# Head attention in another order of its halves, with batch 1's entry between the first of them

## The chip, the cores and the metric

The kernel runs on the eight cores of one Trainium2 chip. Each core does the same work on its own two batch entries ("batch 0" and "batch 1" below, 128 tokens of 256 features each); nothing passes between cores. The time is the device time of the slowest core in microseconds, the median of several runs. A core has TensorE (PE in the profile, its weight loads PEld), VectorE (DVE), ScalarE (ACT), GpSimd (POOL) and SyncE (SP, which only issues transfers). Every engine runs its own list of instructions in order, and the lists wait for each other by semaphores.

## What is computed

One decoder layer with three parts, each added to its input and followed by a layer norm: grouped attention with rotary positions, a head attention in which every head group attends both to the tokens and to a context, and a mixture of experts. The change concerns the second:

```python
ln_out = _ln(hidden_states, ln_w, ln_b)
q  = _ln(_fp8_linear(ln_out, wq,  wq_scale,  q_in_scale),  qln_w, qln_b)
k  = _ln(_fp8_linear(ln_out, wk,  wk_scale,  k_in_scale),  kln_w, kln_b)
v  =     _fp8_linear(ln_out, wv,  wv_scale,  v_in_scale)
core = _gqa(q, k, v)
qx = _ln(_fp8_linear(ln_out, wqx, wqx_scale, qx_in_scale), qxln_w, qxln_b)
kx, vx = split(cond @ w_kv_x.T);  kx = _ln(kx, kxln_w, kxln_b)
xout = _gqa(qx, kx, vx)
catq = _div_clamp_fp8(concatenate([core, xout]), proj_smooth)
return (catq @ wproj.T) * (proj_in_scale * proj_w_scale)
```

`_fp8_linear` divides its input by a scale per feature, clamps it, rounds it to bfloat16 and then to 8-bit floating point, and multiplies. There are 8 head groups of 128 features with two query heads each.

## The kernel before

**Stages.** Stage A is the first attention, stage L the way into head attention ("entry"), stage B head attention, stage C the experts. `build` writes each engine's list by hand as a sequence of calls of the stages' functions; that order and the semaphores decide everything.

**The entry, per batch.** At the end of A, VectorE adds the out product to the residual (`end_a`, L436), takes moments (L438, L169), GpSimd makes the root (L164, L166), VectorE normalises (L173), takes moments again (`first_norm`) and normalises a second time to z (`second_norm`, the L173 that writes sb_z). TensorE transposes z (L722), ScalarE applies the weight and bias of the norm in two activations of 128 x 128 (`affine`, L729). There are four *kinds* of input (for q, qx, k, v), each with its own division scale. `rounds` on VectorE multiplies by the reciprocals of the four scales (two operations, L745), then rounds with five operations over all kinds, 1024 wide (L637, L638, L639, L749, L750). Each result is stored as a high part by ScalarE (`highs`, L737, eight activations) and a low part by VectorE (`lows`, L757, eight operations), since TensorE multiplies both.

**Head attention.** The 8 groups are 4 *pairs*. A *half* is the self or the cross attention of a pair for a batch: 16 halves, even ones self, odd ones cross. Two halves of the same pair and batch are a *unit*. The order before is: pair = h // 4, batch = h // 2 % 2, that is halves 0 and 1 of batch 0, 2 and 3 of batch 1, then the next pair. Per half H: TensorE projects q and kv three halves ahead (`project_q`, `project_kv`, L1074 and L1075 from x, L1092 to L1094 from the context for odd halves); VectorE takes moments of them (`moments`, L957, L961); GpSimd makes the roots (L838 to L841); ScalarE normalises q (`norm_q`, L896), keeps v and the turned q and k (L902, L907, L910); VectorE normalises k (`norm_k`, L968); TensorE makes scores (L1120); VectorE takes maxima (L975), ScalarE exponentials (L917), VectorE the reciprocal of the sums (L980), GpSimd multiplies (`weights`, L846), TensorE turns the weights and multiplies by v (L1128, L1135), VectorE scales the result (L985). Once a unit, five VectorE operations round it (L637 to L639, L997, L1000), and TensorE makes the out product.

**Weights.** Each pair has projection weights w8 (loaded into sb_w by GpSimd, L806), out-product weights wp (L809) and context weights, which SyncE loads as sb_wc_raw (L684) and which ScalarE (high part, L889) and GpSimd (low part, L829) split. There are two buffers of each, so pair 2's go in place of pair 0's. GpSimd also loads `sel` for the experts (L1269, 2560 KB) within half 4. Banks: z of batch 0 is transposed into bank 0, of batch 1 into bank 7.

## Time and profile before

| | |
|---|---|
| median of 3 runs | 297.85 us (297.85 to 297.95) |
| the profiled execution | 297.02 us, of which its slowest core spans 295.2 us |
| spans of the eight cores | 293.8 to 295.2 us |
| busy share of the span | PE 81%, DVE 70%, ACT 61%, POOL 53% |
| chain that ended last, by engine | PE 49%, DVE 26%, ACT 11%, POOL 8% |

A row of the timeline gives the start in microseconds of the span, the length, the engine and the line of the program, the operation with its tiles (written tile first), and, in brackets, for how long the engine had been idle and what ended that. A following "x8" is a run of eight such instructions whose busy time is summed. A window gives the busy time of every engine and the clock that TensorE was granted, 1.00 being 2.4 GHz and 0.50 being 1.2 GHz.

Stage A ends near 57 us, the entry overlaps it and ends for batch 0 near 62; the last out product of head attention starts at 185.27 us, and the experts fill the rest.

### The profile page before, as it was taken

The page shows a single profiled execution, that of the slowest core. Times are in us where ns is not written, and L with a number is a line of the kernel's source. Part 1 is how long each engine was busy: PE and PEld are TensorE (multiplying, and loading weights), DVE is VectorE, ACT ScalarE, POOL GpSimd, SP SyncE. Part 2 cuts the span into 40 slices and gives each one's busy share as a digit, 9 for nine tenths or more (in the row PEclk, how much of TensorE's full clock was granted, in tenths as well). Part 3 has the DMA queues.
Part 4 walks back from the last instruction along what each step waited for, and adds up shares of the span by engine and source line. Part 5 has one row for each costly group of instructions (what it writes and reads, how often), then busy time and mean ns, then how long its engine had stood idle before and what let it go on. Part 6 is the DMA issues. An engine that isn't in the chain of part 4 may idle for free.

```text
span 295.2 us, 4939 instructions; the slowest of 8 cores (293.8 to 295.2 us)
## 1 busy us (share of the span) xinstructions
...
## 2 busy tenths in 40 slices
...
GB/s 100 145 125 193 95 0 0 71 38 250 234 268 1 215 0 233 149 189 62 13 0 2 71 1 53 61 48 192 191 154 162 107 171 194 173 168 49 0 2 37
DMA packets 11148, 31.13 MB, mean 105 GB/s; under 512 B 2545, under 2 KB 4338, under 8 KB 10482
## 3 DMA queue, kind: packets, MB, share of 16 engines
...
q10 hardware_dynamic: 546, 0.27, 0.3%
...
## 4 chain that ended last, share of the span: by engine, by line
PE 49%; DVE 26%; ACT 11%; POOL 8%; issue 4%; DMA 1%; POOLq 0%; ACTq 0%; DVEq 0%
PE bank L1494 7%; PE bank L1495 7%; PE bank L1496 7%; ACT sb_probs L264 4%; POOL sb_b_probs L846 3%; PE bank L1511 3%; PE bank L1120 3%; PE bank L1513 3%; PE bank L1512 3%; PE bank L1135 3%; DVE sb_b_st L957 3%; ACT sb_b_probs L917 2%; DVE sb_b_magic L638 2%; PE bank L1145 2%; PE bank L1128 2%
## 5 line engine op out<-in xcount | busy, mean ns | idle before, releaser
L1288 POOL TENSOR_TENSOR sb_e_wl<-sb_e_raw,sb_e_wh 128x768 fp32r<-128x768 f32 x37 | 68.8, 1864 | 24.5 <-ACT sb_e_wh L1304 24.5
L1494 PE MATMUL bank<-sb_x_h,sb_e_wh 128*128 128x256 f32 x160 | 46.0, 287 | 0.0
L1495 PE MATMUL bank<-sb_x_h,sb_e_wl 128*128 128x256 f32 x160 | 45.7, 286 | 0.0
L1496 PE MATMUL bank<-sb_x_l,sb_e_wh 128*128 128x256 f32 x160 | 45.6, 285 | 0.0
L1342 ACT ACTIVATE sb_e_hid_h<-bank 128x256 fp32r<-128x256 f32 x40 | 15.4, 384 | 33.4 <-DVE bank L1436 31.2
L1304 ACT ACTIVATE sb_e_wh<-sb_e_raw 128x768 fp32r<-128x768 f32 x40 | 33.7, 845 | 0.0
L1494 PEld LDWEIGHTS bank<-sb_x_h,sb_e_wh 128*128 128x128 f32 x160 | 31.2, 195 | 0.0
L1496 PEld LDWEIGHTS bank<-sb_x_l,sb_e_wh 128*128 128x128 f32 x160 | 31.1, 195 | 0.0
L1495 PEld LDWEIGHTS bank<-sb_x_h,sb_e_wl 128*128 128x128 f32 x160 | 31.1, 195 | 0.0
L846 POOL TENSOR_TENSOR sb_b_probs<-sb_b_probs,sb_b_precip 128x512 f32<-128x512 f32 x16 | 19.7, 1229 | 20.7 <-DVE sb_b_precip L980 20.7
L1438 DVE TENSOR_TENSOR sb_e_hid_l<-bank,sb_e_hid_h 128x256 fp32r<-128x256 f32 x40 | 17.0, 425 | 19.5 <-ACT sb_e_hid_h L1342 19.5
L164 POOL TENSOR_SCALAR sb_ln_veps<-sb_ln_mv 128x1 f32<-128x1 f32 x8 | 3.1, 382 | 50.0 <-DVE sb_ln_mv L169 49.9
L1074 PE MATMUL bank<-sb_w,sb_xq_h 128*128 128x512 f32 (+1 forms) x64 | 24.5, 395 | 4.5 <-DVE sb_xq_l L757 4.5
L917 ACT ACTIVATE sb_b_probs<-bank,sb_b_negmax 128x128 f32<-128x128 f32 x64 | 22.6, 368 | 7.6 <-DVE sb_b_negmax L975 7.6
L896 ACT ACTIVATE sb_normed<-bank,sb_b_nbias,sb_b_nrstd 128x128 f32<-128x128 f32 x64 | 24.2, 476 | 4.1 <-POOL sb_b_nbias L841 4.1
L1436 DVE TENSOR_TENSOR bank<-sb_e_gated,bank 128x256 f32<-128x256 f32 x40 | 17.1, 427 | 11.2 <-PE bank L1503 11.1
L1385 DVE TENSOR_TENSOR sb_e_gated<-sb_e_sg,bank 128x256 f32<-128x256 f32 x40 | 16.8, 421 | 9.9 <-PE bank L1496 7.1
L1511 PE MATMUL bank<-sb_e_wh,sb_e_hid_h 128*128 128x256 f32 x80 | 22.8, 285 | 0.8 <-DVE sb_e_hid_l L1438 0.8
L957 DVE BATCH_NORM_STATS2 sb_b_st<-bank 128x6 f32<-128x128 f32 x96 | 21.0, 283 | 3.0 <-PE bank L1075 2.1
L1513 PE MATMUL bank<-sb_e_wh,sb_e_hid_l 128*128 128x256 f32 x80 | 22.7, 283 | 0.0
L1075 PE MATMUL bank<-sb_w,sb_xq_l 128*128 128x512 f32 (+1 forms) x64 | 22.6, 369 | 0.0
L1512 PE MATMUL bank<-sb_e_wl,sb_e_hid_h 128*128 128x256 f32 x80 | 22.5, 282 | 0.0
...
## 6 DMA issues: line engine op xcount, KB each, us to landing
...
sb_w<-w_pairs POOLq DMA_DIRECT2D x4, 1536.0 KB, 8.9
sb_sel<-sel POOLq DMA_DIRECT2D x1, 2560.0 KB, 11.7
...
```

What stands on the lines that cost most here:

```text
L846: pool.tensor_tensor(probs[:, s], probs[:, s], ap_bcast(precip[:, s], 2, P), ALU.mult).then_inc(p_ready, 1)
L917: ins = act.activation(probs[:, s, i, :], bank_s[s][:, i * P:(i + 1) * P], ACT.Exp, bias=negmax[:, s, i:i + 1], accum_out=psum_[:, s, i:i ...
L957: ins = dve.bn_stats(st[:, s, i, :], src)
L1074: pe.matmul(out, e.x_h[:, b, kind, c, :], w8[gp % 2][:, c, cols], start=(c == 0), stop=False)
L1288: pool.tensor_tensor(w_l[k][:], e.raw[t % RAWS][:], w_h[k][:].bitcast(F32), ALU.subtract).then_inc(w_ready, 1)
L1304: act.activation(w_h[k][:], e.raw[t % RAWS][:], ACT.Copy).then_inc(w_high, 1)
L1494: pe.matmul(bank[:, 0:NT], w_h[k][:, col], e.x_h[:, c, :], start=(c == 0), stop=False)
L1495: pe.matmul(bank[:, 0:NT], w_l[k][:, col], e.x_h[:, c, :], start=False, stop=False)
L1496: mm = pe.matmul(bank[:, 0:NT], w_h[k][:, col], e.x_l[:, c, :], start=False, stop=(c == KC - 1))
L1511: pe.matmul(out, hid_h[p][:, own(b)], wd_h, start=(t == 0), stop=False)
L1512: pe.matmul(out, hid_h[p][:, own(b)], wd_l, start=False, stop=False)
L1513: mm = pe.matmul(out, hid_l[p][:, own(b)], wd_h, start=False, stop=(t == TILES - 1))
```

## The change

- The half order: halves 0 to 3 are pairs 0 and 1 of batch 0, halves 4 to 7 pairs 0 and 1 of batch 1, halves 8 to 11 pairs 2 and 3 of batch 0, halves 12 to 15 of batch 1. Batch 1's entry is needed by the projection of half 4 and not of half 2, and moves between the work of halves 0 to 2 on each engine.
- The entry is done in three parts: (Q), (K, V), (QX). ScalarE divides in the same activation that applies weight and bias (`divide`, eight activations a batch, with `y_scale` and `y_bias` made by two more VectorE operations in `set_up`); `affine` and the two multiplications L745 are gone. The five rounding operations run once a part, 256, 512 and 256 wide.
- Batch 0's entry comes earlier: VectorE adds its residual and takes its moments ahead of a low part of attention (`low(1, 6)`), TensorE transposes its z (now into bank 1) between the products of attention; the rest of batch 1's attention comes behind the first projections.
- Pair 0's context weights are split by GpSimd alone during attention; w8 and wp of pair 1 are loaded before the end of attention (`early_done`). The buffers of w_o and b_o move for this. The parts of pair 2 are split two halves later (high parts in halves 3 and 4, low in 4 and 5), pair 3's where they were; w8 is loaded in halves 3 and 5 (before 2 and 6), wp in 10 and 12 (before 8 and 12).

VectorE from the sums of half 0 (L980) to those of half 1, before: moments of half 2 in banks 0 and 2 (L957, L961), normalised k (L968), maxima (L975), moments of half 3, the scaled result (L985).

```order
L980 RECIPROCAL sb_b_precip<-sb_b_psum 128x4
L957 BN_STATS sb_b_st<-bank0 128x6 x4
L957 BN_STATS sb_b_st<-bank2 128x6 x2
L961 BN_AGGR sb_b_mv<-sb_b_st 128x2 x6
L968 TENSOR_SCALAR sb_normed<-bank2,sb_b_mv,sb_b_nrstd 128x128 x2
L975 TENSOR_REDUCE sb_b_negmax<-bank7 128x4
L957 BN_STATS sb_b_st<-bank1 128x6 x4
L957 BN_STATS sb_b_st<-bank3 128x6 x2
L961 BN_AGGR sb_b_mv<-sb_b_st 128x2 x6
L985 TENSOR_TENSOR sb_b_y0<-bank6,sb_smooth_r 128x512
L980 RECIPROCAL sb_b_precip<-sb_b_psum 128x4
```

VectorE from the sums of half 0 to the maxima of half 1, after (L1041 is the reciprocal of the sums, L672 to L674, L791 and L792 the rounding, L1018 and L1022 moments, L1029 normalised k, L1036 maxima).

```order
L1041 RECIPROCAL sb_b_precip<-sb_b_psum 128x4
L672 TENSOR_SCALAR sb_l_y<-sb_l_y 128x512
L673 TENSOR_SCALAR sb_l_magic<-sb_l_y 128x512
L674 TENSOR_SCALAR sb_l_magic<-sb_l_magic 128x512
L791 TENSOR_TENSOR sb_l_total<-sb_l_y,sb_l_magic 128x512
L792 TENSOR_TENSOR sb_xq<-sb_l_total,sb_l_magic 128x512
L1018 BN_STATS sb_b_st<-bank0 128x6 x4
L1018 BN_STATS sb_b_st<-bank2 128x6 x2
L1022 BN_AGGR sb_b_mv<-sb_b_st 128x2 x6
L1029 TENSOR_SCALAR sb_normed<-bank2,sb_b_mv,sb_b_nrstd 128x128 x2
L1036 TENSOR_REDUCE sb_b_negmax<-bank7 128x4
```

Between the sums of half 0 and the moments of half 2 five operations of the rounding of (K, V) of batch 1 have moved in.

VectorE from the scaled result of half 0 (L1046) to the moments of half 4, after; before, the sums of half 1 (the last row of the first piece) are followed by those moments at once.

```order
L1046 TENSOR_TENSOR sb_b_y0<-bank6,sb_smooth_r 128x512
L799 SCALAR_TENSOR_TENSOR sb_xq_l<-sb_xq,sb_fold,sb_xq_h 128x128 x4
L1041 RECIPROCAL sb_b_precip<-sb_b_psum 128x4
L672 TENSOR_SCALAR sb_l_y<-sb_l_y 128x256
L673 TENSOR_SCALAR sb_l_magic<-sb_l_y 128x256
L674 TENSOR_SCALAR sb_l_magic<-sb_l_magic 128x256
L791 TENSOR_TENSOR sb_l_total<-sb_l_y,sb_l_magic 128x256
L792 TENSOR_TENSOR sb_xq<-sb_l_total,sb_l_magic 128x256
L1018 BN_STATS sb_b_st<-bank0 128x6 x4
```

The low parts of (K, V) stand ahead of the sums of half 1, and the rounding of QX right behind them.

ScalarE from the turned k of half 0 (L910) to that of half 1, before: high parts of batch 1 (L737), exponentials (L917), normalised q (L896), v (L902), turned q and k (L907, L910).

```order
L910 ACTIVATE sb_kTb<-bank5,sb_norm_b,sb_norm_w 128x256
L737 ACTIVATE sb_xq_h<-sb_xq,sb_fold 128x128 x8
L917 ACTIVATE sb_b_probs,sb_b_psum<-bank6,sb_b_negmax 128x128 x4
L896 ACTIVATE sb_normed<-bank1,sb_b_nbias,sb_b_nrstd 128x128 x4
L902 ACTIVATE sb_vv1<-bank3 128x256
L907 ACTIVATE sb_qTb<-bank4,sb_norm_b,sb_norm_w 128x512
L910 ACTIVATE sb_kTb<-bank5,sb_norm_b,sb_norm_w 128x256
```

The same stretch, after (L963 the turned k, L775 `divide`, L970 exponentials, L949 normalised q).

```order
L963 ACTIVATE sb_kTb<-bank5,sb_norm_b,sb_norm_w 128x256
L775 ACTIVATE sb_l_y<-bank7,sb_y_bias,sb_y_scale 128x128 x2
L970 ACTIVATE sb_b_probs,sb_b_psum<-bank6,sb_b_negmax 128x128 x4
L949 ACTIVATE sb_normed<-bank1,sb_b_nbias,sb_b_nrstd 128x128 x4
L955 ACTIVATE sb_vv1<-bank3 128x256
L775 ACTIVATE sb_l_y<-bank7,sb_y_bias,sb_y_scale 128x128 x6
L960 ACTIVATE sb_qTb<-bank4,sb_norm_b,sb_norm_w 128x512
L963 ACTIVATE sb_kTb<-bank5,sb_norm_b,sb_norm_w 128x256
```

Two pieces of `divide` for Q now stand ahead of the exponentials of half 0, and six for (K, V) and QX between v and the turned q of half 1; the eight high parts are gone from here.

The diff, cut to its core:

```diff
 gpsimd
             A.gpsimd(pool, L.split_context)
             B.load_first(pool)
+            B.split_first_pair(pool)
+            B.load_rest(pool)
             L.gpsimd(pool, 0)
-            B.first_low(pool)
-            L.gpsimd(pool, 1)
-            B.gpsimd(pool, C.load_sel)
+            B.gpsimd(pool, lambda pool: L.gpsimd(pool, 1), C.load_sel)
 scalar
-            end_a = A.scalar(act, lambda act: B.split_pair(act, 0))
-            L.affine(act, 0)
-            end_a()
-            L.highs(act, 0)
-            L.affine(act, 1)
+            L.divide(act, 0, first)
+            L.divide(act, 0, second)
+            end_a(0)
+            L.highs(act, 0, first)
+            L.highs(act, 0, second)
+            L.divide(act, 0, third)
+            end_a(1)
+            L.highs(act, 0, third)
             B.split_pair(act, 1)
-            B.scalar(act, lambda act: L.highs(act, 1), C.split_first)
+            B.scalar(act, {
+                (0, "exps"): lambda: L.divide(act, 1, first),
+                (0, "keep_v"): lambda: L.divide(act, 1, second),
+                (0, "keep_qk"): lambda: L.divide(act, 1, third),
+                (0, "end"): lambda: L.highs(act, 1, first),
+                (1, "keep_p"): lambda: L.highs(act, 1, second),
+                (1, "end"): lambda: L.highs(act, 1, third),
+            }, C.split_first)
 vector
+            end_a = A.vector(dve, L.set_up, lambda dve: norm.moments(dve, stats, 0), lambda dve: L.first_norm(dve, 0))
             L.second_norm(dve, 0)
+            L.rounds(dve, 0, first)
+            L.rounds(dve, 0, second)
+            L.lows(dve, 0, first)
             end_a(0)
-            L.rounds(dve, 0)
-            end_a(1)
...
+            L.lows(dve, 0, second)
+            L.rounds(dve, 0, third)
+
+            def behind_first_moments():
+                L.lows(dve, 0, third)
+                end_a(1)
+                norm.moments(dve, stats, 1)
+
+            B.vector(dve, {
+                (0, "moments"): behind_first_moments,
+                (0, "norm_k"): lambda: L.first_norm(dve, 1),
+                (1, "moments"): lambda: L.second_norm(dve, 1),
+                (1, "norm_k"): lambda: L.rounds(dve, 1, first),
+                (0, "sums"): lambda: L.rounds(dve, 1, second),
+                (1, "maxima"): lambda: L.lows(dve, 1, first),
+                (0, "scaled"): lambda: L.lows(dve, 1, second),
+                (1, "sums"): lambda: L.rounds(dve, 1, third),
+                (2, "maxima"): lambda: L.lows(dve, 1, third),
+            }, lambda dve, part: C.enter(dve, 0, part))
 tensor
-            end_a = A.tensor(pe)
-            L.tensor(pe, 0)
-            end_a()
-            B.tensor(pe, lambda pe: L.tensor(pe, 1), C.end_of_b)
+            end_a = A.tensor(pe, lambda pe: L.tensor(pe, 0))
+            B.tensor(pe, {
+                (0, "project_q"): lambda: end_a(0),
+                (0, "project_kv"): lambda: end_a(1),
+                (0, "scores"): lambda: L.tensor(pe, 1),
+            }, C.end_of_b)
...
+                if n == 6 and b >= 1:
+                    residual(b - 1)
+                    summed(dve)
                 low(b, n)
                 if n == 3 and b >= 1:
                     normalise(b - 1)
                 if n == 6 and b >= 1:
-                    residual(b - 1)
+                    turned_low(dve)
...
+    def early_done(eng):
+        eng.wait_ge(k_spread, NB)
+        eng.wait_ge(stackT_ready, 3 * NB)
+        eng.wait_ge(y_ready, NB - 1)
...
+    bank_z = (banks[1], banks[7])
+    PARTS = ((Q,), (K_, V_), (QX,))
...
+        for t, w in ((e.y_scale, e.ln_wb[:, 0]), (e.y_bias, e.ln_wb[:, 1])):
+            dve.tensor_tensor(t[:], e.in_recip[:], ap_bcast(w, 1, KINDS), ALU.mult)
...
-    def affine(act, b):
+    def divide(act, b, part):
         act.wait_ge(zT_ready, b + 1)
         act.wait_ge(set_up_done, 1)
...
+        if b >= 1:
+            act.wait_ge(xq_ready, parts_until(b - 1, part))
+        for kind in part:
+            for c in range(KC):
+                ins = act.activation(e.y[:, kind, c, :], bank_z[b][:, c * P:(c + 1) * P], ACT.Identity,
+                                     bias=e.y_bias[:, kind, c:c + 1], scale=e.y_scale[:, kind, c:c + 1])
+        ins.then_inc(y_divided, 1)
...
-    def rounds(dve, b):
+    def rounds(dve, b, part):
...
-        for c in range(KC):
-            ins = dve.tensor_tensor(e.y[:, :, c, :], ap_bcast(e.lnT[:, c, b * T:(b + 1) * T], 1, KINDS),
-                                    ap_bcast(e.in_recip[:, :, c], 2, T), ALU.mult)
-        link(ins)
+        dve.wait_ge(y_divided, parts_until(b, part))
...
-    pair = lambda h: h // (2 * NB)
-    batch = lambda h: h // 2 % NB
+    pair = lambda h: h // (4 * NB) * 2 + h // 2 % 2
+    batch = lambda h: h // 4 % NB
...
     def load_rest(pool):
-        pool.wait_ge(a_done, NB)
+        a_early_done(pool)
...
-    highs_at = {4 * gp - 7 + c: (gp, c) for gp in range(2, PAIRS) for c in range(KC)}
-    lows_at = {4 * gp - 6 + c: (gp, c) for gp in range(2, PAIRS) for c in range(KC)}
-    loads_w8_at = {4 * gp - 6: gp for gp in range(2, PAIRS)}
-    loads_wp_at = {4 * gp: gp for gp in range(2, PAIRS)}
+    highs_at = {2 * gp - 1 + c: (gp, c) for gp in range(2, PAIRS) for c in range(KC)}
+    lows_at = {2 * gp + c: (gp, c) for gp in range(2, PAIRS) for c in range(KC)}
+    loads_w8_at = {2 * gp - 1: gp for gp in range(2, PAIRS)}
+    loads_wp_at = {2 * gp + 6: gp for gp in range(2, PAIRS)}
...
         roots(0)
-        for c in range(KC):
-            split_low(pool, 1, c)
+        meanwhile(pool)
+        split_low(pool, 1, 0)
         roots(1)
...
             weights(H)
             if H == 0:
+                split_low(pool, 1, 1)
                 roots(2)
...
+    def split_first_pair(pool):
+        pool.wait_ge(e.wc_loaded[0], 16)
         for c in range(KC):
-            split_low(pool, 0, c)
+            pool.tensor_copy(wc_h[0][:, c], e.wc_raw[0][:, c]).then_inc(wc_first, 1)
...
```

## Rows read from the trace of the kernel before

**Rows 1.** Windows: length, busy PE, PEld, DVE, ACT, POOL, granted clock, DMA share, GB/s

```profile
65.00:71.00 6.00, 2.36 (x12) 1.64 (x12) 5.70 (x14) 3.15 (x8) 5.10 (x6) 1.00 0.93 269
71.40:80.70 9.30, 6.88 (x25) 5.84 (x26) 6.49 (x31) 7.00 (x24) 3.69 (x6) 0.50 0.91 219
81.40:94.30 12.90, 11.44 (x71) 9.79 (x71) 7.76 (x34) 10.36 (x34) 7.09 (x13) 0.99 0.43 148
```

**Rows 2.** Timeline of the way in: start, length, engine, line, operation, [idle before <-releaser]

```profile
44.10 1.13 PE L568 MATMUL bank<-sb_w_o,sb_aT 128*128 128x256 f32 x4 [0.25 <-ACT sb_aT L284]
...
46.95 0.41 DVE L436 TENSOR_TENSOR sb_xres<-sb_xres,bank 128x256 f32<-128x256 f32 x1
...
51.75 2.53 POOL L829 TENSOR_TENSOR sb_wc_l<-sb_wc_raw,sb_wc_h 128x512 fp32r<-128x512 f32 x2
...
51.81 1.35 DVE L173 TENSOR_SCALAR sb_z<-sb_xres,sb_ln_mv,sb_ln_rstd 128x256 f32<-128x256 f32 x1 [0.98 <-POOL sb_ln_rstd L166]
...
53.69 0.81 ACT L729 ACTIVATE sb_lnT<-bank,sb_ln_wb 128x128 f32<-128x128 f32 x2 [1.46 <-PE bank L722]
...
60.34 0.76 PE L1074 MATMUL bank<-sb_w,sb_xq_h 128*128 128x512 f32 x1 [3.10 <-DVE sb_xq_l L757]
```

**Rows 3.** Timeline of batch 1's entry and the first scores, 65 to 84 us

```profile
65.00 0.51 DVE L961 BATCH_NORM_AGGREGATE sb_b_mv<-sb_b_st 128x2 f32<-128x6 f32 x6
...
68.35 0.69 DVE L749 TENSOR_TENSOR sb_l_total<-sb_l_y,sb_l_magic 128x1024 bf16<-128x1024 bf16 x1
...
69.07 2.94 POOL L829 TENSOR_TENSOR sb_wc_l<-sb_wc_raw,sb_wc_h 128x512 fp32r<-128x512 f32 x2
...
69.08 1.79 DVE L750 TENSOR_TENSOR sb_xq<-sb_l_total,sb_l_magic 128x1024 bf16<-128x1024 bf16 x1
...
73.11 2.08 PE L1120 MATMUL bank<-sb_kTb,sb_qTb 128*128 128x128 f32 x8 [0.85 <-ACT sb_kTb L910]
...
75.83 2.18 DVE L757 SCALAR_TENSOR_TENSOR sb_xq_l<-sb_xq,sb_fold,sb_xq_h 128x128 fp32r<-128x128 bf16 x8
...
82.61 1.06 PE L1120 MATMUL bank<-sb_kTb,sb_qTb 128*128 128x128 f32 x8
```

**Rows 4.** Timeline, VectorE alone, 80 to 95 us: idle time and its releasers

```profile
80.90 0.51 DVE L961 BATCH_NORM_AGGREGATE sb_b_mv<-sb_b_st 128x2 f32<-128x6 f32 x6
...
83.79 0.73 DVE L968 TENSOR_SCALAR sb_normed<-bank,sb_b_mv,sb_b_nrstd 128x128 f32<-128x128 f32 x2 [2.38 <-POOL sb_b_nbias L841]
...
88.60 1.46 DVE L957 BATCH_NORM_STATS2 sb_b_st<-bank 128x6 f32<-128x128 f32 x6 [0.82 <-PE bank L1075]
...
92.04 0.69 DVE L975 TENSOR_REDUCE sb_b_negmax<-bank 128x4 f32<-128x512 f32 x1 [0.83 <-PE bank L1120]
...
94.31 0.18 DVE L980 RECIPROCAL sb_b_precip<-sb_b_psum 128x4 f32<-128x4 f32 x1 [0.65 <-ACT sb_b_probs L917]
```

**Rows 5.** Groups of one shape: operation, tiles, count | busy us, mean ns | idle

```profile
L638 DVE TENSOR_SCALAR sb_b_magic<-sb_b_y 128x512 uint16<-128x512 uint16 x2 | 0.6, 294 | 0.1
...
L997 DVE TENSOR_TENSOR sb_b_total<-sb_b_y,sb_b_magic 128x512 bf16<-128x512 bf16 x2 | 0.8, 425 | 0.1
...
L698 DVE TENSOR_TENSOR sb_fold<-sb_in_scale,sb_w_scale 128x8 f32<-128x8 f32 x1 | 0.2, 166 | 0.0
```

**Rows 6.** Timeline, GpSimd's weights (L846) of halves 2, 4, 6 and 8

```profile
94.56 1.04 POOL L846 TENSOR_TENSOR sb_b_probs<-sb_b_probs,sb_b_precip 128x512 f32<-128x512 f32 x1 [1.61 <-DVE sb_b_precip L980]
...
108.06 1.49 POOL L846 TENSOR_TENSOR sb_b_probs<-sb_b_probs,sb_b_precip 128x512 f32<-128x512 f32 x1
...
120.63 1.40 POOL L846 TENSOR_TENSOR sb_b_probs<-sb_b_probs,sb_b_precip 128x512 f32<-128x512 f32 x1 [0.64 <-DVE sb_b_precip L980]
...
133.94 1.49 POOL L846 TENSOR_TENSOR sb_b_probs<-sb_b_probs,sb_b_precip 128x512 f32<-128x512 f32 x1
```

**Rows 7.** DMA issues: transfer, count, KB each, median us from issue to landing

```profile
sb_w<-w_pairs POOLq DMA_DIRECT2D x4, 1536.0 KB, 8.9
...
sb_sel<-sel POOLq DMA_DIRECT2D x1, 2560.0 KB, 11.7
```

More of the change, by code:

```diff
@@ L625 @@
 KINDS = 4
+Q, K_, V_, QX = range(KINDS)
 FP8_MAX = 448.0
@@ L750, in rounds, with lows @@
         dve.tensor_tensor(flat(e.xq[:, b]), flat(e.total[:]), flat(e.magic[:]), ALU.subtract).then_inc(xq_ready, 1)
-    def lows(dve, b, kinds=range(KINDS)):
-        dve.wait_ge(xq_ready, b + 1)
-        for kind in kinds:
+    def lows(dve, b, part):
+        dve.wait_ge(xq_ready, parts_until(b, part))
+        for kind in part:
             dve.wait_ge(x_high, KINDS * b + kind + 1)
```

138 lines of the change are left out of this document (76 added, 62 removed).

## The prediction

> **What bounds the kernel now.** I read the windows of busy time first. Between 65 and 71 us TensorE is busy 2.36 us of 6.0 and VectorE 5.70; between 71.4 and 80.7 TensorE is granted half its clock (0.50, the 1.2 GHz level) and no engine is full; between 81.4 and 94.3 TensorE has 11.44 of 12.9 at 0.99 and VectorE 7.76 [rows 1]. So the way into head attention is a chain of waits, and only the halves after it are near an engine's limit. Next I read the timeline of that way in. TensorE's first projection of head attention starts at 60.34 after an idle 3.10 that ends with VectorE's low parts [rows 2], and batch 1's entry stands on VectorE between the first moments (they end at 65.00 + 0.51 = 65.51) and the first scores at 73.11 [rows 3]. Last I read VectorE's idle time behind it: 2.38, 0.82, 0.83 and 0.65 us [rows 4]. The change takes batch 1's entry out of the first place and puts it into the second. So two things count: the lead that batch 0 wins, and what the inserted pieces cost VectorE before the sums of half 2 (94.31 [rows 4]). From there the old and the new kernel have nearly the same work per half.
>
> **The lead.** Two more small operations stand in the set-up, 0.17 us each [rows 5], with ScalarE waiting near them: between 0 and 0.33, I take 0.15, since ScalarE's wait covers part. Batch 0's residual starts at 46.95, though the out product that it reads ends at 44.10 + 1.13 = 45.23; z itself takes 1.35 us to 53.16, started just after a GpSimd L829 (51.75, two in 2.53) [rows 2]. In the new order the residual and its moments stand ahead of the low part they waited behind, and L829 of pair 0 is done long before, in attention. Residual from 45.3, statistics, GpSimd's root, normalisation, a second round of both and z give 50.1: 3.0 earlier. From z the steps are the transpose and ScalarE's two `divide` pieces of Q (0.81 for two, the row of the old `affine`, 53.69 [rows 2]), then the rounding. A rounding is three one-input and two two-input operations: 0.294 and 0.425 at 512 wide [rows 5], so 3 x 0.294 + 2 x 0.425 = 1.73 for (K, V), 1.88 with the gaps between operations. At 256 wide I take 0.23 and 0.29 (the step from 512 to 1024, about 0.13 and 0.27, halved and subtracted): 1.27, or 1.41 with gaps. Lows cost 2.18 / 8 each [rows 3], 0.6 a kind with gaps. 50.1 + 1.4 + 1.41 + 1.88 + 0.6 and about 1.1 of hand-overs, batch 1's end of attention among them, is 56.5 for the first projection, against 60.34 [rows 2]. First moments then end at 62.0 instead of 65.5 and first scores start at 67.9 instead of 73.1, 5.2 us early, since the rounding of batch 1 with its operation of 1.79 [rows 3] is no longer ahead of them.
>
> **Where it is spent.** `divide` makes eight activations of one batch where `affine` made two: 8 x 0.405 = 3.2 against 0.81 on ScalarE [rows 2]; VectorE loses the two multiplications (1.3) but pays 1.41 + 1.88 + 1.41 = 4.7 for a rounding in three parts. On ScalarE the (K, V) pieces of batch 1 stand behind the exponentials of half 0 and norm_q of half 1: by my walk from 73.65 to 75.2. VectorE, done with sums of half 0 at about 73.4, waits 1.85 us for them, then rounds (K, V) from 75.2 to 77.6, 0.5 of it blocked by a split of GpSimd, and only then takes the moments of half 2. These end at 79.4, against 80.90 + 0.51 = 81.41 [rows 4]: **2.0 of the lead of 5.2 is left**. The QX pieces of `divide` and the later `keep_qk` of half 1 are at no cost, because VectorE then waits for GpSimd's roots of half 2 (2.38 in the old trace [rows 4]); without that cover they would be worth their 0.81.
>
> Behind those roots VectorE has new work until the sums of half 2: lows Q 0.6, lows (K, V) 1.15, rounding QX 1.41, lows QX 0.6, together 3.76. The rounding of QX stands right behind the sums of half 1, which release GpSimd's weights L846. How this goes is seen at 69.07: L829 begins, VectorE's L750 begins 0.01 later and takes 1.79, where its sister L749 took 0.69 just before [rows 3]. L846 takes some 1.04 us, so I add 0.9: 4.65. (The Trainium skill, "SBUF — State Buffer", section "Who interferes with whom", says that VectorE and GpSimd share a port pair, that whoever issues first holds it for its whole instruction and the other fully blocks. The 1.79 of L750 agrees, and the rule speaks against this placing; without it the sum would come out 0.9 lower.) Idle time to absorb it in that stretch: 0.82 + 0.83 + 0.65 = 2.30 [rows 4]; the 2.38 ahead of norm_k stays, as the pieces stand behind it. So 4.65 - 2.0 - 2.3 = **+0.35 us** at the weights of half 2 (94.56 [rows 6]).
>
> **What only moves.** The high and low parts of pair 2's context weights go from halves 1 to 3 into halves 3 to 5. Two halves that hold such lows take 108.06 - 94.56 = 13.50 and 133.94 - 120.63 = 13.31; two halves without take 120.63 - 108.06 = 12.57 [rows 6]. So the move gives some 0.75 in halves 2 and 3 and takes 0.74 in halves 4 and 5: nothing in the sum, and pair 3's stay in place. The half order itself costs nothing, each half doing the same work. w8 of pair 1 is now asked for while attention still runs and is in early. SP's raw expert tiles wait some 4 us longer, far ahead of use. The split of pair 0 fits GpSimd's long idle in attention; its end-of-attention and out product on TensorE are in time already.
>
> **Sum.** 0.35 on the span of the profiled run (295.2 to 295.55), so 297.02 becomes 297.4 there. That run lies 0.83 below the median of 297.85, and the difference is carried over: 297.85 + 0.35 = **298.2**.
>
> **Rivals.**
> 1. *The lead is kept.* VectorE's idle in the window of 81.4 to 94.3 is 12.9 - 7.76 = 5.1 us [rows 1], more than the 4.65 to be put in. If TensorE and ScalarE let VectorE use it all, through the earlier scores, or the blocking isn't met, the 2.0 us stay: 295.85. Against it: the largest piece of that idle, 2.38, lies ahead of the pieces, and the maxima that ScalarE's exponentials wait for stand behind them.
> 2. *TensorE falls to its low level ahead of the first scores* (slower). It was busy 2.36 of 6.0 between 65 and 71, and then the clock was 0.50 up to 80.7 [rows 1]. Scores took 2.08 there and 1.06 at the high level at 82.61 [rows 3]. In the new kernel the stretch between the second projection and the first scores (about 65 to 68) is as thin, but shorter; my walk takes the high level. If the level is 0.50 at the first scores, exponentials, `divide` of (K, V) and moments of half 2 come 1.0 later, half of the lead of 2.0 is gone and the sum is 299.2. It decides if scores of half 0 take above 1.5 us. For it: TensorE already waited in the stretch before. Against: it takes only the two turns of half 0 to fill it.
> 3. *The weights of pair 3 come late.* sel is 2560 KB, 11.7 us to landing; a w8 1536 KB, 8.9 [rows 7]. w8 of pair 3 is now asked for after half 5 (near 115.5), one half sooner, but sel, asked near 109, still moves to about 121. If queued behind it at the same rate, it lands 1536 / 2560 x 11.7 = 7.0 later, at 128; the projection of half 10 wants it near 126.5, estimated from the weights of half 6 at 120.63 and half of 13.31 [rows 6]. Price between 0 and 1.7, nearer to 0 if they share the queues; as a rival 1.7, which makes 299.9.
> 4. *The change doesn't do what it says*: the lead isn't won, because z is late, say. Then the pieces still cost and it ends as in rival 2 or above; I count it there.
>
> **How the numbers follow.** About 0.2%, 0.6 us, is what a measurement of this kernel can tell from no change. Forecast 0.38 (297.2 to 299.0 by itself, from the 0.9 of blocking and from 0.8 of unsure hand-overs): 0.05 of it faster, 0.24 the same, 0.09 slower. The kept lead 0.32, all but 0.01 faster. The low clock 0.20, of which 0.03 the same. The late weights 0.10, slower. Faster 0.36, same 0.28, slower 0.36. The range reaches from the kept lead, 295.8, to the late weights at 300.0.
>
> **What would show it.** Right: z(0) near 50, first projection near 56.5, first scores near 68, moments of half 2 ended near 79.4, the rounding of QX of batch 1 at over 2 us beside an L846, sums of half 2 within 0.5 of 94.3, the pair of halves 4 and 5 longer than that of 2 and 3. A kept lead shows as sums of half 2 at 92.5 and every later half so much sooner. A low clock shows as 0.50 at the first scores; late weights as TensorE idle in half 7, ended by a DMA. The forecast is wrong at its root if VectorE isn't what the weights of half 2 wait for: if its idle ahead of those sums stays above 1 us.

## The result and the profile after

The changed kernel takes **299.79 us** (median of 5 runs) against 297.85 us: the ratio is 1.0062, 95% interval 1.0040 to 1.0084. It is slower by more than a measurement of this kernel leaves unsure. One of the five, 311.5 us, was slow, with the four cores of one die granted a clock of 0.78 to 0.86, and does not count in the ratio. The time lies inside the predicted range, near its upper end; the likeliest case, 298.2 us and no change to be told, was not what happened.

Spans and granted clocks of three cores of the profiled run, from the view of all cores:

```profile
core 1: 295.4 us, clock 0.945
...
core 3: 298.0 us, clock 0.933
...
core 6: 297.6 us, clock 0.939
```

Before, the cores lay within 293.8 to 295.2 us; now they lie within 295.2 to 298.0. A kernel's time is that of its slowest core, and the cores have come apart. That is the first thing to explain.

The way in on core 3, the slowest, in the timeline (lines are those of the changed program: L461 residual, the L200 of sb_z the second normalisation, L1144 projection, L1022 end of moments, L1190 scores, L672 and L791 rounding, L891 GpSimd's weights, L1029 normalised k, L1018 moments, L1046 scaled result, L1041 reciprocal of the sums):

```profile
45.06 0.42 DVE L461 TENSOR_TENSOR sb_xres<-sb_xres,bank 128x256 f32<-128x256 f32 x1
...
49.90 0.42 DVE L200 TENSOR_SCALAR sb_z<-sb_xres,sb_ln_mv,sb_ln_rstd 128x256 f32<-128x256 f32 x1 [0.40 <-POOL sb_ln_rstd L193]
...
57.20 0.76 PE L1144 MATMUL bank<-sb_w,sb_xq_h 128*128 128x512 f32 x1 [1.59 <-DVE sb_xq_l L799]
...
61.56 0.51 DVE L1022 BATCH_NORM_AGGREGATE sb_b_mv<-sb_b_st 128x2 f32<-128x6 f32 x6
...
68.28 1.16 PE L1190 MATMUL bank<-sb_kTb,sb_qTb 128*128 128x128 f32 x8 [1.10 <-ACT sb_kTb L963]
...
74.99 0.89 DVE L672 TENSOR_SCALAR sb_l_y<-sb_l_y 128x512 bf16<-128x512 bf16 x1 [1.60 <-ACT sb_l_y L775]
...
78.69 0.51 DVE L1022 BATCH_NORM_AGGREGATE sb_b_mv<-sb_b_st 128x2 f32<-128x6 f32 x6
...
81.60 0.73 DVE L1029 TENSOR_SCALAR sb_normed<-bank,sb_b_mv,sb_b_nrstd 128x128 f32<-128x128 f32 x2 [2.40 <-POOL sb_b_nbias L886]
...
87.56 1.03 POOL L891 TENSOR_TENSOR sb_b_probs<-sb_b_probs,sb_b_precip 128x512 f32<-128x512 f32 x1
...
87.58 1.16 DVE L791 TENSOR_TENSOR sb_l_total<-sb_l_y,sb_l_magic 128x256 bf16<-128x256 bf16 x1
...
88.98 1.28 DVE L1018 BATCH_NORM_STATS2 sb_b_st<-bank 128x6 f32<-128x128 f32 x6
...
92.89 0.69 DVE L1046 TENSOR_TENSOR sb_b_y<-bank,sb_smooth_r 128x512 bf16<-128x512 f32 x1 [0.35 <-PE bank L1205]
...
93.59 0.18 DVE L1041 RECIPROCAL sb_b_precip<-sb_b_psum 128x4 f32<-128x4 f32 x1
```

Against [rows 2 to 4]: z ends at 50.32 (before 53.16), the first projection starts at 57.20 (60.34), first moments end at 62.07 (65.51), first scores start at 68.28 (73.11), moments of half 2 end at 79.20 (81.41), the sums of half 2 come at 93.59 (94.31). The lead is there, and nearly all of it is spent by half 2, as forecast. But on average it is not all spent: over the eight cores, moments of half 2 end 2.2 us earlier than before, and the weights of half 2 start 0.7 earlier (93.22 against 93.92).

So the loss comes later. GpSimd's weights (L891) of halves 2, 4, 6, 8 and 10, roots (L883), low parts of the context weights (L874) and the projections from the context (L1162), same core:

```profile
93.84 1.04 POOL L891 TENSOR_TENSOR sb_b_probs<-sb_b_probs,sb_b_precip 128x512 f32<-128x512 f32 x1 [0.69 <-DVE sb_b_precip L1041]
...
106.86 1.40 POOL L891 TENSOR_TENSOR sb_b_probs<-sb_b_probs,sb_b_precip 128x512 f32<-128x512 f32 x1 [0.64 <-DVE sb_b_precip L1041]
...
116.66 0.24 POOL L883 TENSOR_SCALAR sb_b_nmean<-sb_b_mv 128x4 f32<-128x4 f32 x1 [2.19 <-DVE sb_b_mv L1022]
...
118.98 1.25 POOL L874 TENSOR_TENSOR sb_wc_l<-sb_wc_raw,sb_wc_h 128x512 fp32r<-128x512 f32 x1
...
120.20 1.48 POOL L891 TENSOR_TENSOR sb_b_probs<-sb_b_probs,sb_b_precip 128x512 f32<-128x512 f32 x1
...
120.49 0.47 PE L1162 MATMUL bank<-sb_wc_h,sb_c_h 128*128 128x512 f32 x1 [1.90 <-POOL sb_wc_l L874]
...
133.88 1.26 POOL L874 TENSOR_TENSOR sb_wc_l<-sb_wc_raw,sb_wc_h 128x512 fp32r<-128x512 f32 x1
...
135.10 1.49 POOL L891 TENSOR_TENSOR sb_b_probs<-sb_b_probs,sb_b_precip 128x512 f32<-128x512 f32 x1
...
135.39 0.75 PE L1162 MATMUL bank<-sb_wc_h,sb_c_h 128*128 128x512 f32 x1 [1.91 <-POOL sb_wc_l L874]
...
149.42 1.40 POOL L891 TENSOR_TENSOR sb_b_probs<-sb_b_probs,sb_b_precip 128x512 f32<-128x512 f32 x1 [0.64 <-DVE sb_b_precip L1041]
```

Two halves take 106.86 - 93.84 = 13.02, then 13.34, 14.90 and 14.32 us. In [rows 6] the first three were 13.50, 12.57 and 13.31, and the fourth was 146.51 - 133.94 = 12.57. Twice TensorE is idle for 1.9 us, and both times what ends it is the second low part of a pair, 0.25 us earlier. That low part stands behind the roots (116.66), for which GpSimd itself had waited. The projections of halves 9 and 11 in the kernel before (core 5) have no idle time in front:

```profile
119.60 0.39 PE L1092 MATMUL bank<-sb_wc_h,sb_c_h 128*128 128x512 f32 x1
...
132.14 0.39 PE L1092 MATMUL bank<-sb_wc_h,sb_c_h 128*128 128x512 f32 x1
```

The windows of core 3 right behind the two waits (length, busy PE, PEld, DVE, ACT, POOL, granted clock, DMA share, GB/s):

```profile
122.00:126.00 4.00, 4.00 (x22) 3.62 (x21) 2.32 (x12) 1.69 (x6) 2.30 (x5) 0.60 0.55 187
136.00:140.00 4.00, 4.00 (x21) 3.38 (x20) 2.14 (x14) 1.32 (x4) 1.07 (x3) 0.65 0.01 4
```

and of core 1 behind its own two waits of 1.90:

```profile
121.00:125.00 4.00, 4.00 (x32) 3.67 (x31) 3.34 (x13) 2.88 (x13) 2.40 (x5) 1.00 0.25 83
135.00:139.00 4.00, 4.00 (x33) 3.66 (x32) 3.29 (x13) 2.40 (x11) 2.04 (x4) 1.00 0.00 0
```

After the same wait TensorE is granted 0.60 and 0.65 on core 3 and 1.00 on core 1. Here is where the cores come apart. The starts of L846 / L891, subtracted from half to half, give one number per step, and it is the same on every core to some hundredths except in the two steps with the wait (a range is given over the eight cores):

| step of the weights | before | after |
|---|---|---|
| half 1 to 2 | 5.20 | 6.29 |
| 2 to 3 | 6.00 | 6.08 |
| 3 to 4 | 7.49 | 6.93 |
| 4 to 5 | 5.72 | 5.79 |
| 5 to 6 | 6.85 | 7.55 |
| 6 to 7 | 5.81 | 6.54 or 6.55 on four cores, 7.51 to 7.75 on four |
| 7 to 8 | 7.49 | 7.39 to 7.49 |
| 8 to 9 | 5.72 | 6.04 to 6.07 on four cores, 7.46 to 7.53 on four |

From half 9 on every step is as before. Cores 3 and 6 take the long value in both places, and they are the slowest; cores 1 and 2 take it in neither. On all eight cores the long value goes with a stretch at 0.50 behind the wait, the short one with 1.00 throughout.

The steps add up to the loss. On the mean of the cores the weights of half 2 come 0.7 us sooner than before, the steps without a wait (2 to 6, and 7 to 8) cost 0.25, and the two with the wait 2.3: the weights of half 9 start 1.9 us later (140.89 against 139.01), and on the latest core 2.9 (142.57 against 139.66).

### The profile page after: what moved, and what is told of

Its sections match the earlier page's. It is cut to its first block, busy times and chain, and to the rows that moved or that the text cites. A ratio compares the mean times of both kernels' runs of the same rounds, so it can differ in the third digit from the quotient of the medians.

```text
span 298.0 us, 4976 instructions; the slowest of 8 cores (295.2 to 298.0 us)
## 1 busy us (share of the span) xinstructions
PE 240.8 (81%) x1564; PEld 206.1 (69%) x1564; DVE 204.7 (69%) x618; ACT 183.9 (62%) x515; POOL 155.8 (52%) x180
## 4 chain that ended last, share of the span: by engine, by line
PE 46%; DVE 27%; ACT 13%; POOL 7%; issue 4%; DMA 1%; POOLq 0%; ACTq 0%; DVEq 0%
PE bank L1566 7%; PE bank L1567 6%; PE bank L1568 6%; ACT sb_probs L291 4%; DVE sb_b_st L1018 4%; PE bank L1583 3%; PE bank L1585 3%; PE bank L1584 3%; ACT sb_b_probs L970 3%; PE bank L1190 2%; DVE sb_b_magic L673 2%; PE bank L1205 2%; PE bank L1215 2%; POOL sb_b_nrstd L885 2%; POOL sb_b_probs L891 2%
## 5 line engine op out<-in xcount | busy, mean ns | idle before, releaser
L891 POOL TENSOR_TENSOR sb_b_probs<-sb_b_probs,sb_b_precip 128x512 f32<-128x512 f32 x16 | 19.6, 1224 | 19.0 <-DVE sb_b_precip L1041 19.0
L949 ACT ACTIVATE sb_normed<-bank,sb_b_nbias,sb_b_nrstd 128x128 f32<-128x128 f32 x64 | 24.2, 476 | 5.9 <-POOL sb_b_nbias L886 5.9
L970 ACT ACTIVATE sb_b_probs<-bank,sb_b_negmax 128x128 f32<-128x128 f32 x64 | 22.6, 368 | 7.0 <-DVE sb_b_negmax L1036 6.8
L883 POOL TENSOR_SCALAR sb_b_nmean<-sb_b_mv 128x4 f32<-128x4 f32 x16 | 4.1, 256 | 42.3 <-DVE sb_b_mv L1022 42.3
L1144 PE MATMUL bank<-sb_w,sb_xq_h 128*128 128x512 f32 (+1 forms) x64 | 23.6, 383 | 2.6 <-DVE sb_xq_l L799 2.5
L1018 DVE BATCH_NORM_STATS2 sb_b_st<-bank 128x6 f32<-128x128 f32 x96 | 20.8, 283 | 4.0 <-PE bank L1164 3.1
L885 POOL TENSOR_TENSOR sb_b_nrstd<-sb_b_nvar,sb_b_minus_half 128x6 f32<-128x6 f32 x16 | 21.8, 1360 | 1.3
```

The costliest lines, as they stand in the source:

```text
L885: link(pool.tensor_tensor(nrstd[:, s], nvar[:, s], e.minus_half[:], ALU.pow))
L891: pool.tensor_tensor(probs[:, s], probs[:, s], ap_bcast(precip[:, s], 2, P), ALU.mult).then_inc(p_ready, 1)
L970: ins = act.activation(probs[:, s, i, :], bank_s[s][:, i * P:(i + 1) * P], ACT.Exp, bias=negmax[:, s, i:i + 1], accum_out=psum_[:, s, i:i ...
L1018: ins = dve.bn_stats(st[:, s, i, :], src)
```

## The experiments

Ratios are to the kernel before, measured together with each run. My theory behind the result: **the wait**, that is, the new half order needs the low parts of pairs 2 and 3 sooner, the change makes them one half ahead of their use, and TensorE waits. The rival: VectorE's added work in halves 1 and 2, as forecast, and the later waits only cover it.

**1. Low parts one half sooner.**

```diff
-    highs_at = {2 * gp - 1 + c: (gp, c) ...}
-    lows_at = {2 * gp + c: (gp, c) ...}
+    highs_mid = {2 * gp - 1: (gp, 0) ...}
+    highs_at = {2 * gp - 1: (gp, 1) ...}
+    lows_at = {2 * gp - 1 + c: (gp, c) ...}
```

The high part of `highs_mid` is made by ScalarE behind `keep_p`, that of `highs_at` at the end of the half.

> The changed kernel, but the high and low parts of the context weights of pairs 2 and 3 are each made one half sooner (low parts in halves 3 and 4, 5 and 6), so that none is made in the half just ahead of the projection that needs it. Theory of the wait (TensorE's projection of halves 9 and 11 waits 1.90 us for the second low part of its pair, and after the wait it may run at 1.2 GHz): both waits vanish, the step from the weights of half 6 to those of half 7 falls from 6.5 to 7.7 us to 5.8 on all cores and that from half 8 to half 9 from 6.1 to 7.5 to 5.7; time 299.6 - 2.5 = 297.1 us (296.3 to 297.8). Rival (VectorE's added work in halves 1 and 2 is what costs; the waits only cover idle time that would show up elsewhere): 299.0 to 299.8 us, and the same weights times from half 9 on.

Measured: 296.99 us, ratio 0.9982 (0.9961 to 1.0003). Low parts (L877) and the projections that need them (L1167), timeline of core 3:

```profile
112.17 1.28 POOL L877 TENSOR_TENSOR sb_wc_l<-sb_wc_raw,sb_wc_h 128x512 fp32r<-128x512 f32 x1
...
119.19 0.40 PE L1167 MATMUL bank<-sb_wc_h,sb_c_h 128*128 128x512 f32 x1
...
125.61 1.29 POOL L877 TENSOR_TENSOR sb_wc_l<-sb_wc_raw,sb_wc_h 128x512 fp32r<-128x512 f32 x1
...
132.57 0.39 PE L1167 MATMUL bank<-sb_wc_h,sb_c_h 128*128 128x512 f32 x1
```

No bracket stands behind L1167: the wait is gone. The step from half 6 to 7 is 5.87 and that from 8 to 9 is 5.63 on all eight cores. The change with this one repair is faster than the change as made by 0.8%, and no slower than the kernel before. The rival wanted the weights of half 9 at the same time as in the change; they start 2.1 us sooner on the mean of the cores (138.81). The theory of the wait holds; the rival falls as an account of the whole.

**2. The same for pair 2 alone.**

> As the run before, but only pair 2's parts are made one half sooner; pair 3's stay as in the changed kernel. Theory of the wait, if each wait counts for itself: the step from half 6 to half 7 falls to 5.8 us, that from half 8 to half 9 stays at 6.1 to 7.5; time 298.3 us (297.7 to 298.9), about half way. Rival: no gain, 299.0 to 299.8 us.

Measured: 298.57 us, ratio 1.0052 (1.0033 to 1.0070). Core 3, projections of halves 9 and 11:

```profile
117.72 0.39 PE L1167 MATMUL bank<-sb_wc_h,sb_c_h 128*128 128x512 f32 x1
...
132.50 0.47 PE L1167 MATMUL bank<-sb_wc_h,sb_c_h 128*128 128x512 f32 x1 [1.90 <-POOL sb_wc_l L877]
```

The step from half 6 to 7 is 5.78, that from 8 to 9 still 6.05 on three cores and 7.47 to 7.49 on five. On those three the wait is shorter, 1.27 to 1.62 us. The steps do what was expected; the time hardly does: 298.57 lies in the range that was written down, but beside the kernel before it is a gain of 0.1% on the change, not half of 0.8%. The slowest core is one that takes the long value, and with eight cores one wait is nearly enough to have one.

**3. The half order alone, entries as before.**

```diff
-    pair = lambda h: h // (2 * NB)
-    batch = lambda h: h // 2 % NB
+    pair = lambda h: h // (4 * NB) * 2 + h // 2 % 2
+    batch = lambda h: h // 4 % NB
...
```

The waits, splits and loads that go with the order are the changed kernel's.

> The kernel before with the new half order and its waits, splits and loads alone; the entries of both batches stay where they were. Theory of the wait: the two waits of TensorE on the low parts appear here too, while no lead is won at the entry; 297.85 + 0.7 to 1.9 for the first and 0.3 to 1.8 for the second gives 300.0 us (299.0 to 301.5), at least as slow as the changed kernel. Rival (the half order costs nothing, the entry's placing does): 297.6 to 298.2 us.

Measured: 298.62 us, ratio 1.0046 (1.0027 to 1.0064), outside both expected ranges: slow, but less than expected. Core 3, projection of half 2 (L1076) and of halves 9 and 11 (L1094):

```profile
74.09 0.77 PE L1076 MATMUL bank<-sb_w,sb_xq_h 128*128 128x512 f32 x1
...
118.69 0.47 PE L1094 MATMUL bank<-sb_wc_h,sb_c_h 128*128 128x512 f32 x1 [1.90 <-POOL sb_wc_l L831]
...
133.57 0.47 PE L1094 MATMUL bank<-sb_wc_h,sb_c_h 128*128 128x512 f32 x1 [1.90 <-POOL sb_wc_l L831]
```

Both waits are there, so they come with the half order. But L1076 has no idle time: before, the projection of half 2 waited 1.40 us for batch 1's low parts, and now half 2 is batch 0's. The step from half 0 to 1 is 9.38 instead of 10.54: 1.16 us gained that I hadn't counted. That from 2 to 3 is 5.45 instead of 6.00, and for another reason, which the prediction did count: before, GpSimd's weights of half 3 (100.57) stood behind pair 2's first low part, and here that part has moved out of half 2. Before, core 5:

```profile
99.32 1.29 POOL L829 TENSOR_TENSOR sb_wc_l<-sb_wc_raw,sb_wc_h 128x512 fp32r<-128x512 f32 x1
```

**4. Batch 0's early way in alone.**

```diff
-            B.first_low(pool)
+            B.split_first_pair(pool)
             L.gpsimd(pool, 0)
...
+                if n == 6 and b >= 1:
+                    residual(b - 1)
+                    summed(dve)
                 low(b, n)
```

> The kernel before with batch 0's earlier way in alone: pair 0's context weights split by GpSimd during attention, batch 0's residual and moments ahead of the low part of attention; half order, batch 1's entry and the rounding in one piece as before. If z being early is worth something by itself: z some 2.5 us sooner, first projection 1 to 2.5 sooner, time 296.5 us (295.5 to 297.3). If batch 1's entry, which starts after attention's end near 57 us and stands ahead of the first scores, holds everything anyway: first scores within 0.7 of 73.1 and 297.3 to 298.0 us.

Measured: 297.13 us, ratio 0.9992 (0.9977 to 1.0007): no change. (The time itself lies in the first expected range, but the kernel before took 297.48 beside it.) Core 5, z (L171), TensorE's turn of z (L723), first projection (L1079), the last rounding operation of batch 1 (L751), first scores (L1125):

```profile
48.84 0.41 DVE L171 TENSOR_SCALAR sb_z<-sb_xres,sb_ln_mv,sb_ln_rstd 128x256 f32<-128x256 f32 x1 [0.41 <-POOL sb_ln_rstd L164]
...
52.48 0.38 PE L723 MATMUL bank<-sb_ident,sb_z 128*128 128x128 f32 x2
...
59.56 0.76 PE L1079 MATMUL bank<-sb_w,sb_xq_h 128*128 128x512 f32 x1 [3.77 <-DVE sb_xq_l L758]
...
68.39 1.79 DVE L751 TENSOR_TENSOR sb_xq<-sb_l_total,sb_l_magic 128x1024 bf16<-128x1024 bf16 x1
...
72.42 2.08 PE L1125 MATMUL bank<-sb_kTb,sb_qTb 128*128 128x128 f32 x8 [0.85 <-ACT sb_kTb L915]
```

On the mean of the eight cores z is ready 3.2 us sooner than before (49.44 against 52.66), the first projection starts 0.1 sooner (59.74 against 59.85), and the first scores no sooner (72.59 against 72.53). The lead is lost at once: TensorE turns z at 52.48 on core 5, 3.2 us after it is ready, and in the kernel before at 53.21, 0.05 after. What stands behind that, ScalarE's work and batch 1's rounding, stands where it stood.

**5. `divide` of (K, V) sooner**, on top of 1:

```diff
-                (0, "exps"): lambda: L.divide(act, 1, first),
-                (0, "keep_v"): lambda: L.divide(act, 1, second),
+                (0, "exps"): lambda: (L.divide(act, 1, first), L.divide(act, 1, second)),
...
-                (1, "norm_k"): lambda: L.rounds(dve, 1, first),
-                (0, "sums"): lambda: L.rounds(dve, 1, second),
+                (1, "norm_k"): lambda: (L.rounds(dve, 1, first), L.rounds(dve, 1, second)),
```

> On top of lows_one_half_sooner: ScalarE's divide pieces for (K, V) of batch 1 go ahead of the exponentials of half 0, and VectorE rounds (K, V) ahead of the sums of half 0. Theory (VectorE's wait of 1.60 us for these pieces, ahead of the moments of half 2, eats the lead of the entry): moments of half 2 end near 76 instead of 78 us, the weights of half 1 come 1.0 to 2.0 us sooner, time 297.0 - 1.5 = 295.5 us (295.0 to 296.0). Rival (ScalarE's turned k of half 1 holds the maxima of half 1 anyway, or the later exponentials of half 0 do): the weights of half 1 at the same time within 0.3 us and 296.7 to 297.3 us.

Measured: 296.05 us, ratio 0.9947 (0.9928 to 0.9966). Core 4, VectorE: last operation of the rounding of (K, V), end of moments of half 2, normalised k of half 2:

```profile
73.44 0.42 DVE L790 TENSOR_TENSOR sb_xq<-sb_l_total,sb_l_magic 128x512 bf16<-128x512 bf16 x1
...
75.16 0.52 DVE L1025 BATCH_NORM_AGGREGATE sb_b_mv<-sb_b_st 128x2 f32<-128x6 f32 x6
...
78.70 0.73 DVE L1032 TENSOR_SCALAR sb_normed<-bank,sb_b_mv,sb_b_nrstd 128x128 f32<-128x128 f32 x2 [3.03 <-POOL sb_b_nbias L887]
```

Moments of half 2 end at 75.68, as expected: 2.4 us sooner than on the same core of the changed kernel (78.08). The gain in time is 0.35%, some 1.0 us where 1.5 was expected, and 296.05 lies just outside the expected range: the wait for the roots grows from 2.40 to 3.03, and the weights of half 1 come 1.2 us sooner on the mean of the cores (85.80 against 87.02).

**6. The rounding of QX in VectorE's idle time**, on top of 1:

```diff
-                (1, "maxima"): lambda: L.lows(dve, 1, first),
-                (1, "sums"): lambda: L.rounds(dve, 1, third),
+                (2, "moments"): lambda: (L.rounds(dve, 1, third), L.lows(dve, 1, first)),
```

> On top of lows_one_half_sooner: the rounding of QX of batch 1 and the low part of Q move from behind the sums and the maxima of half 1 to right behind the moments of half 2, where VectorE is idle for 2.40 us waiting for GpSimd's roots. Theory (VectorE's pieces behind those roots, with 0.87 us of blocking by GpSimd's weights, make the step from the weights of half 1 to those of half 2 6.3 us instead of 5.2): that step falls to 5.2 to 5.5, time 297.0 - 0.9 = 296.1 us (295.8 to 296.5). Rival (the roots of half 2 slow down beside these operations by as much): 296.8 to 297.4 us.

Measured: 295.75 us, ratio 0.9943 (0.9925 to 0.9962). Core 0, VectorE: the rounding's fourth operation (1.16 us in the change), normalised k, maxima of half 2:

```profile
79.12 0.29 DVE L790 TENSOR_TENSOR sb_l_total<-sb_l_y,sb_l_magic 128x256 bf16<-128x256 bf16 x1
...
80.95 0.73 DVE L1033 TENSOR_SCALAR sb_normed<-bank,sb_b_mv,sb_b_nrstd 128x128 f32<-128x128 f32 x2 [0.69 <-POOL sb_b_nbias L888]
...
89.00 0.69 DVE L1040 TENSOR_REDUCE sb_b_negmax<-bank 128x4 f32<-128x512 f32 x1 [0.59 <-PE bank L1195]
```

The operation takes 0.29 us, the wait for the roots is 0.69 and not 2.40, and the step from half 1 to 2 is 5.21 on five cores (5.82 to 5.91 on three, whose next step is shorter by as much). So the pieces that I had put the loss on do cost about 1.1 us; they were not the whole loss.

**7. The half order with timely low parts, entries as before.** The edit of 3 with that of 1.

> half_order_alone with the low parts made as in lows_one_half_sooner: the entries stay as in the kernel before. By the steps measured in those two runs: 1.15 us gained up to the weights of half 1 and 0.55 in half 2, 0.17 + 0.70 + 0.06 lost and 0.64 gained behind it, together 1.4 less than before: 296.0 to 296.5 us beside 297.5 of the kernel before. If this holds, the gain of lows_one_half_sooner over the kernel before is the half order's, and the new placing of the entries adds nothing. Rival (the gain is the entries'): 297.2 to 297.8 us.

Measured: 295.29 us, ratio 0.9930 (0.9912 to 0.9948), better than the expected range. The half order by itself is a gain of 0.7% once the low parts are made in time. The change's other half, the new placing of the entries, costs some of it: with the same low parts the full change stands at 0.9982.

**8. Both repairs, two low parts in one even half.** The edits of 1, 5 and 6, with

```diff
-    lows_at = {2 * gp - 1 + c: (gp, c) ...}
+    lows_at = {2 * gp: gp for gp in range(2, PAIRS)}
```

> lows_one_half_sooner, divide_kv_sooner and qx_rounding_in_idle together, and both low parts of a pair in one even half (halves 4 and 6). Theory: a low part made in an odd half costs 0.55 to 0.7 us in the next step (7.49 against 6.93, 7.56 against 6.85), since VectorE's rounding of a unit starts there, one in an even half 0.1; so 1.0 us less besides the 1.5 and 0.9 of the two others: 297.0 - 3.4 = 293.6 us (293.0 to 295.0). Rival (GpSimd's two low parts in one half delay its weights by as much as is saved): 294.5 to 295.5 us.

Measured: 293.89 us, ratio 0.9885 (0.9866 to 0.9904). The time lies in the expected range, but the theory on even halves is not borne out: the steps from half 3 to 9 are 6.94, 7.24, 6.48, 7.23, 6.48 and 5.64, together 40.0; in experiment 1 they are 7.49, 5.89, 7.57, 5.87, 6.95 and 5.63, together 39.4.

**9. Both repairs, low parts as in 1.**

> lows_one_half_sooner, divide_kv_sooner and qx_rounding_in_idle together, the low parts one a half in halves 3 to 6 and not two in one even half. In all_three_lows_even the six steps from the weights of half 3 to those of half 9 took 40.0 us together, in lows_one_half_sooner 39.4. If that is the placing of the low parts alone, this run is 0.6 us faster than all_three_lows_even: ratio to the kernel before 0.9865, 293.6 us on a scale of 297.6. Rival (steps differ because the first halves came sooner): the same ratio as all_three_lows_even, 0.9885.

Measured: **293.20 us, ratio 0.9864 (0.9842 to 0.9887)**, as expected and faster than both kernels. The ratio alone does not exclude the rival, 0.9885, which lies inside the interval. The steps do: from half 3 to 9 they are 39.4 together on every core, with first halves as early as in experiment 8. The slowest and the fastest core:

```profile
core 1: 291.4 us, clock 0.943
...
core 5: 289.6 us, clock 0.955
```

The cores are together again: 1.8 us apart, as against 2.8 in the change.

**10. The edit of 7 with batch 0's early way in.**

> half_order_lows_sooner with batch 0's earlier way in as in early_batch0_alone. Theory (batch 1's entry on VectorE stands ahead of the first scores and holds them, so batch 0's lead at z is worth nothing until that entry is moved behind them): the same as half_order_lows_sooner, ratio 0.993, 295.2 to 295.8 us on a scale of 297.6. Rival (the new half order sets the lead free, since batch 1 is needed one unit later): 0.985 to 0.989, 293.1 to 294.3 us.

Measured: 295.33 us, ratio 0.9937 (0.9917 to 0.9957), the same as experiment 7. Batch 0's early way in is worth nothing in either half order while batch 1's entry stands where it stood. That it is the rounding on VectorE ahead of the first scores that holds them was not tried by itself.

**11. The second low part ahead of the roots.** One edit on the change: in halves 5 and 7 GpSimd makes the low part first and then the roots.

> The changed kernel with one edit: the second low part of pairs 2 and 3 stands ahead of GpSimd's roots in halves 5 and 7 and not behind them; no part changes its half. Theory of the wait: TensorE's two waits of 1.90 us on the low part vanish, the step from half 6 to half 7 falls from 6.5 to 7.7 us to 5.8 to 5.9 and that from half 8 to half 9 from 6.1 to 7.5 to 5.6 to 5.8; the low part now runs beside VectorE's rounding of halves 5 and 7, which may be blocked by up to 1.2 us each time: 297.0 to 298.3 us. Rival (the waits are not what costs): 299.0 to 299.8 us.

Measured: 298.51 us, ratio 1.0032 (1.0016 to 1.0048). The steps from half 6 to 7 and 8 to 9 are 5.79 and 5.63 on all cores, so the waits are gone. But the step from half 5 to 6 is 8.39 instead of 7.55 and that from 7 to 8 is 7.89. Core 3, VectorE's rounding of a unit (L673, L674) and the low part (L874):

```profile
111.46 1.15 DVE L673 TENSOR_SCALAR sb_b_magic<-sb_b_y 128x1024 uint16<-128x1024 uint16 x1
...
112.64 1.87 DVE L674 TENSOR_SCALAR sb_b_magic<-sb_b_magic 128x1024 bf16<-128x1024 bf16 x1
...
112.94 1.28 POOL L874 TENSOR_TENSOR sb_wc_l<-sb_wc_raw,sb_wc_h 128x512 fp32r<-128x512 f32 x1
```

L674 takes 1.87 us, from 0.3 ahead of the low part to 0.3 behind it; the same operation on the same tiles has a mean of 0.448 in the change. The low part only changed the engine that waits for it: from the weights of half 3 to those of half 9 it is now 40.4 us on every core, as much as on cores 1 and 2 of the change (40.4), which keep their clock, and less than on cores 3 and 6 (42.6 and 42.7), which lose it twice. What this edit gains is the clock.

## Why the prediction was right or wrong

**The way in: right.** z at 50.1 (measured 50.3 on core 3), first projection at 56.5 (57.2), first moments at 62.0 (62.1), scores at 67.9 (68.3), moments of half 2 at 79.4 (79.2), a lead of 2.0 there (2.2 over the cores). VectorE's wait of 1.85 us for `divide` of (K, V) was 1.60. The time of a rounding in parts was right too: 0.23 and 0.29 at 256 wide.

**The pieces behind the roots: right in kind, mis-sized in what they cost.** By themselves they take 0.60 + 1.13 + 2.16 + 0.60 = 4.5 us, near the 4.65, with an operation of 1.16 where 0.29 was due (0.9 of blocking was put in). The rule of the Trainium skill that was weighed there ("SBUF — State Buffer", section "Who interferes with whom") agrees with this 1.16: GpSimd's weights began at 87.56, the operation 0.02 later. The 1.87 of experiment 11 doesn't settle it, since that operation began ahead of the low part and yet outlasted it. But the sum at the weights of half 2 is off by 1.05 us, to the good: they came 0.7 sooner on the mean of the cores, where I had 0.35 later. VectorE's stretch from the normalised k behind the roots to the sums of half 2 shows where. Before (core 5) it is 94.31 - 83.79 = 10.52 us with 2.53 idle, the three of [rows 4] and one of 0.23 that I left out; after (core 3) it is 93.59 - 81.60 = 11.99 with 0.35 idle. So the idle time took up 2.18, near the 2.30 allowed, and the busy part grew by 3.65, not 4.65. From start to start the pieces take 4.34, and the operations that were there before take 0.7 less, 0.37 of it the two rounds of moments (1.28 each, 1.48 and 1.46 before); why, no run shows. The term that is off is the 4.65. With 0.35 idle the sign of being wrong at the root, above 1 us, did not come; the sign of sums within 0.5 of 94.3 failed by 0.2 us.

**What only moves: this step failed.** "Nothing in the sum, and pair 3's stay in place. The half order itself costs nothing, each half doing the same work." I priced the low parts by what they cost where they stand and did not ask who waits for them. The price was near: halves 2 and 3 gave 13.50 - 13.02 = 0.48 where I had 0.75, halves 4 and 5 took 13.34 - 12.57 = 0.77 where I had 0.74. Before, pair 2's second low part was made in half 3 and its projection stood in TensorE's half 6. Now it is made in half 5. Pair 3's is made in half 7 as ever, but the new order takes pair 3's cross attention as half 11 and not 13, so its projection stands in half 8 and not 10. Making and using lie one half apart, GpSimd makes the part at the end of its half, and TensorE waits 1.90 us twice. The two steps with the wait are 0.73 and 0.34 longer than before where TensorE keeps its clock, 1.7 to 1.9 and 1.7 to 1.8 where it is granted half. Experiments 1, 3 and 11 show it: the waits come with the half order alone and go when the low part alone is moved. On the other side of the same step, the half order by itself gained 1.16 us at the projection of half 2 that I hadn't seen (experiment 3). With the parts made one half sooner, and the waits gone with that, the change stands at 0.9982 (experiment 1), 297.3 us on the scale of 297.85, where I had 298.2. So that the measured 299.79 lies in the range is luck: its upper end was drawn for another wait.

**Rivals.** The kept lead didn't come. The low clock at the first scores came on three of eight cores; core 0, the row of scores:

```profile
67.32 2.07 PE L1190 MATMUL bank<-sb_kTb,sb_qTb 128*128 128x128 f32 x8 [1.11 <-ACT sb_kTb L963]
```

2.07 us against 1.16 on core 3, and the step from half 0 to 1 is 14.4 to 14.6 there and not 14.1: a price of 0.3 to 0.5, not 1.0, and none of these three is the slowest core. The late weights were the right kind of rival with the wrong transfer: I watched w8 of pair 3 coming from memory behind sel, and in the change no projection waited for it; the weights that were late are those that GpSimd makes. It was close: w8 landed between 122.8 and 126.0 us on the eight cores, 0.2 to 2.8 ahead of the projection that reads it. In experiments 1, 2 and 9, where that projection comes sooner, it waited for the landing on two, three and four cores, by 0.2 to 1.1 us. The time of that rival, 299.9, was near for that reason only by chance.
